# Probabilities times values at the end of the next step: moving one stage of a retention and FP4 feed-forward kernel

### What is the reference?

```python
xn = layernorm(x)                                   # (8, 1024, 256)
# retention
Q = xpos(xn @ W_Q); K = xpos(xn @ W_K, downscale=True); V = xn @ W_V    # 8 heads of 32
scores = (Q @ K.T) * gamma ** (n - m), causal
Y = scores @ V
Yn = (Y - mean(Y)) / sqrt(var(Y) + 1e-5) * gn_weight + gn_bias          # by head
attn = (silu(xn @ W_G) * Yn) @ W_O
# feed-forward, every operand of a product rounded to FP4
h = silu(fp4(xn) @ fp4(w_gate).T) * (fp4(xn) @ fp4(w_up).T)             # 704 wide
ffn = fp4(h) @ fp4(w_down).T
out = x + attn + ffn
```

### What was edited?

For tiles 2 to 5 (`beside`) the products with the state and with the probabilities (`attend`) and keys times values (`outer`) leave the head of the next step and stand at its end, ahead of `score`. They write into columns 128 to 255 of banks 6 and 7, no longer into banks 4 and 5. Queries, values and rotated keys get a second buffer. What follows from `attend` (transposing y, its variance, root and gain, z and its transpose) comes one step later for these tiles, and each engine's list is put in a new order. The low output projection now follows the high one directly. Step 3, which leads into the new order, is written out, and the last step holds the work on y of two tiles besides that of the last.

```diff
+        def beside(t):
+            return 2 <= t < TILES - 2
+        def pow_of(t):
+            return t + 3 if t < 2 else t + 4
...
-        b_yT = [bank[4][:, 0:P], bank[5][:, 0:P]]
+        b_yT_amid = [bank[4][:, 0:P], bank[5][:, 0:P]]
+        b_yT_beside = [bank[turned_bank][:, P:2 * P], bank[qk_bank][:, P:2 * P]]
...
 (TensorE)
             def project_qk(t):
...
+                if t >= 2 and beside(t - 2):
+                    pe.wait_ge(yT_copy, t - 1)
...
             def turn_x(t):
...
+                if t >= 2 and beside(t - 2):
+                    pe.wait_ge(kv_add, t - 1)
...
             def attend(t):
+                b_yT = b_yT_beside if beside(t) else b_yT_amid
                 if later(t):
-                    if not kept(t):
+                    pe.wait_ge(kv_add, t)
+                    if beside(t):
+                        pe.wait_ge(q_copy, t + 2)
+                        pe.wait_ge(h_quant, t + 1)
+                    elif not kept(t):
                         pe.wait_ge(masked1, t + 1)
...
             def step(i):
                 project_qk(i)
+                turn_h_first(i - 2)
                 turn_x(i)
-                turn_z(i - 2)
-                turn_h(i - 2)
-                project_out_low(i - 3)
-                attend(i - 1)
-                outer(i - 1)
+                turn_h_last(i - 2)
+                turn_y(i - 2)
                 down_first(i - 2)
                 gate_up(0, i, gu_c_ready)
-                turn_y(i - 1)
                 gate_up(1, i, gu_b_ready)
                 gate_up(2, i, gu_a_ready)
                 turn_qk(i)
                 project_vg(i)
                 down_middle(i - 2)
+                turn_z(i - 2)
                 down_last(i - 2)
+                attend(i - 1)
+                outer(i - 1)
                 score(i)
                 project_out_high(i - 2)
+                project_out_low(i - 2)
...
             def finish():
-                project_out_low(LAST - 3)
                 project_qk(LAST)
+                turn_h_first(LAST - 2)
                 turn_x(LAST)
-                turn_z(LAST - 2)
-                turn_h(LAST - 2)
+                turn_h_last(LAST - 2)
+                turn_y(LAST - 2)
                 attend(LAST - 1)
                 outer(LAST - 1)
...
 (VectorE)
             def step(i):
-                mask_first(i - 1)
+                residual(i - 3)
+                x_largest(i + 1)
                 rope_sines(i)
                 xq_low_part(i)
-                x_largest(i + 1)
                 x_reciprocal(i + 1)
-                residual(i - 3)
-                z_low_part(i - 2)
-                h_inverse(i - 1)
+                rope_cosines(i)
+                x_inverse(i + 1)
                 h_low_part0(i - 2, b_hT, hT_hi, hT_lo)
+                y_variance(i - 2)
...
                 h_rescale(i - 1)
+                y_product(i - 2)
                 h_products(i)
                 h_largest(i)
+                h_reciprocal(i)
+                h_inverse(i)
                 x_difference(i + 1)
-                y_product(i - 1)
                 x_to_grid(i + 1)
+                x_rescale(i + 1)
+                z_low_part(i - 2)
+                mask_last(i)
+                mask_first(i)
                 keep_state(i - 1)
-                h_reciprocal(i)
-                mask_last(i)
-                x_rescale(i + 1)
...
 (GpSimd)
             def step(i):
-                h_divide(i - 1)
+                gate_gain(i - 1)
+                x_size(i + 1)
                 rope_sum(i)
-                x_size(i + 1)
+                variance(i - 2)
+                root(i - 2)
+                y_gains(i - 2)
                 x_divide(i + 1)
-                variance(i - 1)
-                root(i - 1)
-                y_gains(i - 1)
+                if exists(i + 2):
+                    shift(i + 2)
+                z_sum(i - 2)
+                h_divide(i)
                 if exists(i + 2):
                     x_low_part(i + 2)
-                if exists(i + 2):
-                    shift(i + 2)
-                z_sum(i - 1)
-                gate_gain(i)
...
             def finish():
-                h_divide(LAST - 1)
+                gate_gain(LAST - 1)
                 rope_sum(LAST)
+                variance(LAST - 2)
+                root(LAST - 2)
+                y_gains(LAST - 2)
+                z_sum(LAST - 2)
+                size_last()
+                gate_gain(LAST)
                 variance(LAST - 1)
                 root(LAST - 1)
                 y_gains(LAST - 1)
-                size_last()
                 z_sum(LAST - 1)
-                gate_gain(LAST)
                 variance_last()
                 root_last()
...
 (ScalarE)
             def step(i):
-                xq_high_part(i)
-                h_high_part0(i - 2, b_hT, hT_hi)
-                h_high_part1(i - 2, b_hT, hT_hi)
-                z_high_part(i - 2)
-                copy_y(i - 1)
                 if exists(i + 2):
                     x_mean(i + 2)
                 if exists(i + 2):
                     x_variance(i + 2)
+                h_high_part0(i - 2, b_hT, hT_hi)
+                xq_high_part(i)
+                square_y(i - 2)
+                h_high_part1(i - 2, b_hT, hT_hi)
                 h_magnitude(i - 1)
-                square_y(i - 1)
-                x_magnitude(i + 1)
                 silu_gates(i)
                 copy_keys(i)
+                h_again(i - 1)
+                x_magnitude(i + 1)
                 gate_and_values(i)
+                z_high_part(i - 2)
...
+                copy_y(i - 1)
```

More of the change, by code:

```diff
@@ L168, in block_kernel @@
         qk_sin = sb("qk_sin", [P, 2 * D])
-        qk = sb("qk", [P, 2 * D])
-        val = sb("val", [P, D])
+        qk = sb("qk", [P, 2, 2 * D])
+        val = sb("val", [P, 2, D])
         gate = sb("gate", [P, D])
@@ L202, in block_kernel @@
         bank = [banks[:, n, :] for n in range(8)]
-        turned_bank, out_bank = 6, 0
+        turned_bank, qk_bank, out_bank = 6, 7, 0
         b_xT = bank[turned_bank]
-        b_qk = bank[1]
-        b_qkT = bank[1]
+        b_qk = bank[qk_bank]
+        b_qkT = bank[qk_bank]
         b_gu = [bank[2], bank[3], bank[4][:, 0:2 * F - 4 * GW]]
@@ L219, in block_kernel @@
         h_scale = bank[turned_bank][:, G * HD:G * HD + F // BLOCK]
-        x_magic_home = {0: bank[turned_bank][:, D:2 * D], 1: x_magic_first[:]}
-        w_magic_first = [2, 2, 2, 6]
+        w_magic_first = [2, 2, 2, 0]
         def x_magic_of(t):
-            return x_magic_home.get(t, bank[7][:, D:2 * D])
+            return x_magic[:] if later(t) else bank[turned_bank][:, D:2 * D]
         def by_halves(ap):
@@ L610, in variance, with x_variance_alone, x_root_alone @@
                 pool.wait_ge(y_var, t + 1)
-                if exists(t + 3):
-                    pool.wait_ge(x_moments, t + 4)
+                if exists(pow_of(t)):
+                    pool.wait_ge(x_moments, pow_of(t) + 1)
                 pool.tensor_scalar(var_eps[:], moments[:, 1:], EPS, None, ALU.add).then_inc(var_ready, 1)
             def root(t):
-                pool.wait_ge(var_ready, t + 3)
-                pool.tensor_tensor(rstd[:, (t + 3) % RING, 0:1 + H], var_eps[:], power[:], ALU.pow).then_inc(rstd_ready, 1)
+                pool.wait_ge(var_ready, pow_of(t))
+                pool.tensor_tensor(rstd[:, pow_of(t) % RING, 0:1 + H], var_eps[:], power[:], ALU.pow).then_inc(rstd_ready, 1)
+            def x_variance_alone(t):
+                pool.wait_ge(x_moments, t + 1)
+                pool.tensor_scalar(var_eps[:, 0:1], moments[:, 1:2], EPS, None, ALU.add).then_inc(var_ready, 1)
+            def x_root_alone(t):
+                pool.wait_ge(var_ready, t)
+                pool.tensor_tensor(rstd[:, t % RING, 0:1], var_eps[:, 0:1], power[:, 0:1], ALU.pow).then_inc(rstd_ready, 1)
             def y_gains(t):
-                pool.wait_ge(rstd_ready, t + 3)
+                pool.wait_ge(rstd_ready, pow_of(t))
                 pool.tensor_tensor(heads(y_gain[:]), heads(gate_gn[:, t % 2, 0, :]),
-                                   spread(rstd[:, (t + 3) % RING, 1:1 + H], HD), ALU.mult).then_inc(gain_ready, 1)
+                                   spread(rstd[:, pow_of(t) % RING, 1:1 + H], HD), ALU.mult).then_inc(gain_ready, 1)
             def shift(t):
@@ L694, in second_step, with third_step @@
                 gate_gain(2)
+            def third_step():
+                h_divide(2)
+                rope_sum(3)
+                x_size(4)
+                x_divide(4)
+                x_variance_alone(5)
+                x_root_alone(5)
+                shift(5)
+                h_divide(3)
+                x_low_part(5)
             def step(i):
-                h_divide(i - 1)
+                gate_gain(i - 1)
+                x_size(i + 1)
                 rope_sum(i)
-                x_size(i + 1)
+                variance(i - 2)
+                root(i - 2)
```

(157 more changed lines are left out.)

63 lines of the change are left out of this document (32 added, 31 removed).

### Where does the old version spend its time?

The page is one execution under the profiler, slowest core; times in us unless marked ns, Lnnn a source line. Parts: engine busy times, 40 slices in busy tenths (PEclk is TensorE's granted clock), DMA queues, the critical chain, the costliest instruction groups (busy, mean ns, idle before and its releaser), DMA issues.

```text
span 139.3 us, 3069 instructions; the slowest of 8 cores (138.8 to 139.3 us)
## 1 busy us (share of the span) xinstructions
PE 130.2 (93%) x1163; PEld 110.6 (79%) x1163; DVE 120.0 (86%) x258; ACT 78.3 (56%) x200; POOL 94.5 (68%) x113
## 2 busy tenths in 40 slices
PE   0999989999999999999999999999999999998791
PEld 0997569787788878889888988888888888886691
DVE  0399997899989969998998899889898988999971
ACT  4213899968568585828455755556353706256230
POOL 1568997779969986964975797389737754676500
PEclk9999999999999999999999999999999999999999
DMA  4999999994000000001000100010010001001001
GB/s 131 193 278 322 289 342 265 355 314 172 2 5 2 0 0 5 0 0 42 0 0 0 42 0 0 8 37 0 0 41 4 0 0 42 0 0 42 1 20 55
DMA packets 6030, 10.48 MB, mean 75 GB/s; under 512 B 640, under 2 KB 4352, under 8 KB 5888
## 3 DMA queue, kind: packets, MB, share of 16 engines
q1 hardware_dynamic: 5872, 10.23, 24.3%
q10 hardware_dynamic: 144, 0.07, 0.2%
HBM read 9.24 MB, written 1.05 MB: 74 GB/s over the span
## 4 chain that ended last, share of the span: by engine, by line
PE 74%; DVE 8%; POOL 6%; ACT 4%; issue 2%; DMA 2%; DVEq 0%
PE banks L1503 12%; PE banks L1505 12%; PE banks L1504 12%; PE banks L1509 6%; PE banks L1510 4%; PE banks L1594 4%; PE banks L1727 3%; PE banks L1611 2%; POOL raw L551 2%; PE banks L1579 2%; DMA ident<-const_ident_dram 2%; PE banks L1682 2%; PE banks L1738 2%; PE banks L1648 1%; PE banks L1653 1%
## 5 line engine op out<-in xcount | busy, mean ns | idle before, releaser
L1503 PE MATMUL banks<-w_gu_hi,xqT_hi 128*128 128x512 f32 (+1 forms) x48 | 18.9, 393 | 0.3 <-ACT yT L1253 0.3
L1505 PE MATMUL banks<-w_gu_hi,xqT_lo 128*128 128x512 f32 (+1 forms) x48 | 18.0, 375 | 0.0
L1504 PE MATMUL banks<-w_gu_lo,xqT_hi 128*128 128x512 f32 (+1 forms) x48 | 17.9, 372 | 0.0
L606 POOL TENSOR_TENSOR h_quot<-h,h_inv 128x704 f32<-128x704 f32 x7 | 9.8, 1393 | 11.8 <-DVE h_inv L881 11.7
L593 POOL TENSOR_TENSOR qk<-qk_cos,qk_sin 128x512 f32<-128x512 f32 x8 | 10.9, 1368 | 5.1 <-DVE qk_cos L853 5.1
L1503 PE MATMUL banks<-w_qkvg_hi,xT_hi 128*128 128x512 f32 x32 | 13.3, 415 | 0.0
L618 POOL TENSOR_TENSOR rstd<-var_eps,power 128x9 f32<-128x9 f32 x7 | 12.8, 1826 | 0.5
L1505 PE MATMUL banks<-w_qkvg_hi,xT_lo 128*128 128x512 f32 x32 | 12.6, 394 | 0.0
L1504 PE MATMUL banks<-w_qkvg_lo,xT_hi 128*128 128x512 f32 x32 | 12.5, 391 | 0.0
L1515 PE MATMUL banks<-ident 128*128 128x128 f32 x50 | 8.6, 357 | 3.7 <-DMA ident<-const_ident_dram 3.7
L1509 PE MATMUL banks<-w_dn_both,hT_hi 128*128 128x256 f32 x42 | 11.5, 297 | 0.0
(11 more groups left out here) (174 smaller groups left out, 412.4 us busy)
## 6 DMA issues: line engine op xcount, KB each, us to landing
waves<-const_waves_dram SPq DMA_DIRECT2D x1, 2304.0 KB, 15.0
x_in<-in_x_dram SPq DMA_DIRECT2D x8, 128.0 KB, 7.4
raw<-in_w_gu_dram SPq DMA_DIRECT2D x2, 512.0 KB, 7.8
xT_in<-in_xT_dram SPq DMA_DIRECT2D x8, 128.0 KB, 8.9
out_dram<-y_out SPq DMA_DIRECT2D x8, 128.0 KB, 2.1
waves<-const_waves_dram SPq DMA_DIRECT2D x2, 384.0 KB, 9.1
raw<-in_w_down_dram SPq DMA_DIRECT2D x2, 352.0 KB, 9.4
w_qkg<-in_w_qkg_dram SPq DMA_DIRECT2D x1, 512.0 KB, 8.2
```

The costliest lines, as they stand in the source:

```text
L606: pool.tensor_tensor(blocks(h_quot[:]), blocks(h[:]), spread(h_inv[:]), ALU.mult).then_inc(h_divided, 1)
L1503: pe.matmul(out, hi[:, k], w_hi[:, k], start=start, stop=False)
L1504: pe.matmul(out, hi[:, k], w_lo[:, k], start=False, stop=False)
L1505: return pe.matmul(out, lo[:, k], w_hi[:, k], start=False, stop=stop)
```

### How fast was the old version?

| what | before |
| --- | --- |
| time, median of 3 | 141.15 us |
| span of the profiled execution, slowest core | 139.3 us |
| the other cores | 138.8 to 139.1 us |
| TensorE busy | 130.2 us (93%) |
| VectorE busy | 120.0 us (86%) |
| GpSimd busy | 94.5 us (68%) |
| ScalarE busy | 78.3 us (56%) |
| share of TensorE in the chain that ended last | 74% |
| granted TensorE clock, mean of a core | 0.998 to 1.000 |

### What was predicted before the run?

The prediction took TensorE to bound the steps of tiles 3 to 6, and VectorE and GpSimd the tail. 141.15 us less 0.7 saved plus 0.4 in the tail gave about 140.9 us, between 139.9 and 142.4.

### What happened to the run time?

The edit cost 10.4% of the run time.

With the change the kernel takes 155.88 us (median of 4, 155.75 to 155.99) against 141.12 us before: 1.104 times, 95% interval 1.103 to 1.106. Worked out from the ratio it is 14.7 us slower, far outside the range that was forecast.

What follows compares the result with a forecast made beforehand.

Steps and rivals of the forecast that it cites:

- TensorE sets the pace: Steps of tiles 3 to 6: TensorE busy all 15.00 us between 80 and 95 us, so only its sequence or new waits matter.
- a bound for its new waits: Steps: if VectorE with its waits needs 13.5 us, TensorE stalls 0.3 us in each of four steps.
- VectorE's order: Steps: little room, masks behind the next x tile's quantisation; strongest way to slower, 142.4 us; slower by over 0.2% 0.37.
- The tail: End of kernel: one more GpSimd root, gain product and sum, and two small VectorE operations; 0.4 us lost.
- The 0.7 us that were to be saved: TensorE's sequence: fewer changes between wide and small matmuls, 0.2 us a step over three full steps and part of a fourth.
- 0.18 us a step: Low output projection: placed directly behind the high one, it should save this much of TensorE's queue time.
- 0.10 from the first wide matmul behind small ones: Probability products directly ahead of the scores: saves the first wide matmul's extra time, 0.22 against 0.12 us for the next.
- 0.08 back: TensorE's sequence in a step: some 0.08 us of the saving may come back elsewhere.

### Why was the prediction wrong?

The forecast was 140.9 us, between 139.9 and 142.4, from 0.7 us saved in TensorE's sequence and 0.4 us lost in the tail. It came out at 155.88 us. The main cause is that the change turned a loop that TensorE alone had set (busy for all of 15.00 us) into one in which TensorE waits for VectorE at three places (busy for 13.33 of the same 15). The largest part that the runs single out, 3.6 of 14.7 us, is a buffer that went from PSUM to SBUF and so made VectorE wait for GpSimd.

**TensorE sets the pace, and a bound for its new waits.** The first was right before the change, and the forecast did name VectorE's order as the danger. The step that failed is the size of that danger: the forecast took 13.5 us for VectorE's need in a step, so a stall of TensorE of 0.3 us, and from it 142.4 us for the worst. No row stood behind the 13.5 us. The steps of tiles 5 and 6 came out at 15.27 us.

**The missed part: the rounding buffer of x in SBUF.** The forecast has no term for VectorE's operations getting longer, and the place of their operands does not stand in it. With the buffer in SBUF instead of PSUM both inputs of VectorE's rounding of x (`x_to_grid`) are in SBUF, and it took 1.49 us where it had taken 0.42, with GpSimd's 1.5 us division of h beside it; the rescaling behind it took 0.84 instead of 0.41. That is 1.5 us more in each step on a VectorE that had been busy for 13.87 of 15 us. Two runs show it. With the call that sets the division off put behind these operations, and the buffer still in SBUF, both were back at 0.42 and 0.43 us and the kernel took 152.34 us, 3.6 less. With nothing but the buffer moved to SBUF in the old kernel it took 145.43 us, against 141.33 for the old kernel timed beside it. There the rounding took 0.97 us beside a GpSimd subtraction of 0.73 us, and with the buffer in PSUM 0.42 us beside the same subtraction. The Trainium skill ("SBUF — State Buffer", section "Who interferes with whom") states that a VectorE instruction with two inputs in SBUF contends with a GpSimd instruction that reads SBUF, and that whichever is first holds the shared port to its end. The traces agree: in four pairs in which VectorE's operation started 0.02 to 0.35 us behind GpSimd's, it ended 0.27 or 0.28 us behind it. That a wait for this port is the mechanism rests on this agreement; the runs show that it takes both the operand in SBUF and the overlap.

**Bank 3, the second cause.** In the old order 1.49 us of TensorE's work (the products with state and probabilities and keys times values, 1.07, and the low output projection, 0.42) stood between the transposes of h and the second gate and up product, which overwrites the same bank. The change took that work away and put the rotation's cosines (0.66 us) and y's variance (0.41) ahead of the VectorE operations that take the low parts of h out of the bank and so release it. TensorE waited about 1.07 us there in each of steps 4 to 6. The forecast did not follow this bank. With y's variance and the low part that does not read this bank (`h_low_part0`) put behind, and the division kept apart as above, each of three stretches was 0.76 to 0.78 us shorter and the kernel took 150.51 us, 2.3 less. TensorE still waited 0.42 us there; how much of the wait comes from its own shorter list alone was not tested. It matters which work is put behind: in an order where the cosines were moved back as well, the wait went and the kernel was 1.9 us slower (157.69 us), since GpSimd's root then came too late for VectorE. There the x operations still ran beside GpSimd, so how that order would do without the overlap is open.

**The tail.** For the tail the forecast put 0.4 us on one more root, gain and sum of GpSimd. The direction was right and the size was not: the stretch behind the last silu grew by 5.2 us. About half is one pair of calls. The transpose of y ahead of the last scores waits for the low part of z, which VectorE had behind its own division of the last h, 1.85 us long where it was 0.88 before, again beside a GpSimd operation. TensorE waited 2.25 us on every core. On the slowest core its granted clock was then 0.50 to 0.63 in the windows from 136 to 140 us, the level of 1.2 GHz for most of it, and the last scores took 1.24 us where they had taken 0.73. Four of the eight cores kept the full clock behind the same wait; their tails took 21.8 to 22.1 us against 22.6 to 23.4 on the others, so on the slowest core about 1 of the 5.2 us is an estimate of the clock's part. With the low part first the kernel took 153.36 us, 2.4 less, and on top of the other two changes 147.70, 2.8 less. With that wait gone the tail is still 2.6 us longer than it was. The chain there runs through VectorE's and GpSimd's work on the y of tile 6 and the last root, which starts 2.4 us later behind the last silu than it did (11.2 us, before 8.8) and takes 2.34 us where it took 1.67; which part of that weighs most was not tested.

**The 0.7 us that were to be saved.** The forecast took 0.18 us a step from putting the low output projection behind the high one, 0.10 from the first wide matmul behind small ones, and 0.08 back. The saving at the low output projection is real (it holds the queue 0.24 us, from 0.42), but the step as a whole did not get shorter: with all three changes and the wait that is left taken out it is 13.22 us, against 13.16. The difference came back at other borders: the transposes of h took 0.66 us instead of 0.57, and that of y 0.20 instead of 0.13. What failed here is the reading of one distance between starts as a cost of the switch: what an isolated group seemed to cost was in part time that its neighbours did not pay.

**The account.** Of 14.7 us, 3.6 come back when VectorE's x operations and GpSimd's division are kept apart, 2.3 more by releasing bank 3 earlier, 2.8 more by the order in the tail. 6.1 us stay by the times and 6.8 by the profiled spans. Of the spans about 1.4 are in the step that leads in, 1.0 in the stretch into the last step, 0.9 in the two regular steps, 2.6 in the tail, and 0.9 ahead of tile 2, where executions whose lists are the same up to there differ by nearly as much (55.72 and 56.52). In the step that leads in, VectorE's x_inverse of 16 columns took 1.11 us beside the same division, where it had taken 0.20, and TensorE waited 1.61 us for bank 3 behind it; taking that away was not tried. Nor was the buffer put back in PSUM in the new order.

### What carries over to other kernels?

When a change frees a PSUM bank by moving a buffer to SBUF, look up each VectorE operation that reads it. If it then has both inputs in SBUF and a GpSimd operation has started ahead of it, reckon with an end shortly behind that operation's (0.27 us here) and not with its own time. Moving the call that sets GpSimd off gave 3.6 us back here, with the buffer where it was. When work is taken from one place of a full TensorE's list, ask for every bank that is overwritten behind it how long its readers still need; that slack is part of what the work does there. In a tail, a TensorE wait of 2 us can cost more than itself through the clock, as it did on four of eight cores here.

### What did the runs show of the hardware?

- A VectorE operation on 256 columns with both inputs in SBUF took 0.42 us alone and up to 1.54 us when GpSimd had started 0.02 us earlier on an operation of 1.28 us. With one of the inputs in PSUM it took 0.42 us beside a GpSimd operation too.
- GpSimd pays a little when it is the one that starts second. Its division took 1.39 us alone and 1.50 when it started 0.17 us behind a VectorE operation with both inputs in SBUF, and its subtraction 0.92 instead of 0.73. Where it had started first, by 0.02 and 0.04 us, its operations kept their own 1.28 and 0.73 us.
- It is not only two inputs: a VectorE tensor_scalar of 16 columns with one input and its output in SBUF took 1.11 us beside GpSimd's division, and in the median 0.16 in the same kernel. The two in the step that leads into the new order:

```profile
64.60 1.39 POOL L616 TENSOR_TENSOR h_quot<-h,h_inv 128x704 f32<-128x704 f32 x1 [2.48 <-DVE h_inv L918]
64.90 1.11 DVE L862 TENSOR_SCALAR x_inv<-x_rec 128x16 f32<-128x16 f32 x1
```

- On the slowest cores, waits of TensorE of 2.06 and 2.25 us were each followed by some 3.5 us at or near half the clock, and waits of 1.1 us in the steps were not. Other cores of the same executions kept the clock behind the same waits. In the changed kernel the cores with a mean clock of 0.997 to 0.999 had spans of 152.5 to 152.7 us, those with 0.987 to 0.989 had 153.5 to 154.0.
